# Row sums of the last eleven attention passes in three bursts, and the tail's units laid out anew

### Which function is being tuned?

```python
h   = (x - mu) * rsqrt(var + 1e-5) * ln_gamma + ln_beta
q, k, v = split(h @ w_qkv)                    # 16 heads of 64
attn = softmax(q @ k.T / 8)                   # 4096 keys
x = layernorm(x + (x + (attn @ v) @ w_out))
s = x @ Win                                   # 64 columns
g = einsum(relu(s[..., None] * W1 + b1), W2)  # 64 x 16 hidden
x = layernorm(x + (x + g @ Wout))
```

### What does the change do?

From pass 21 on a pass has three Z units instead of four: at steps 6, 12 and 16 of the pass, of 12, 12 and 8 key blocks, instead of 8 blocks at steps 4, 8, 12 and 16. That leaves 13 steps of each 16 for other units instead of 12. The same units of the tail, in the same order within each kind, are laid over these steps (117 places instead of 108). The tests for a step before a Z, which decide where weighing is put off, follow the new steps.

```diff
@@ -103,13 +103,13 @@
 
 def key_blocks(it, n):
 
-    own = OWN_SUMS[n] if it < SHARED else range(8 * n, 8 * n + 8)
+    own = OWN_SUMS[n] if it < SHARED else range(12 * n, min(12 * n + 12, NKT))
     return [NKT * it + kt for kt in own]
 
 
 def last_sums(it):
 
-    return 1 if it < SHARED else 3
+    return 1 if it < SHARED else 2
 
 
 def added(it):
@@ -117,23 +117,33 @@
     return (len(ADDED) - 1) * (it + 1)
 
 
+def sums_step(D):
+
+    if D <= BUSY:
+        return D % 8 == 0
+    return D % RUN in (0, 6, 12)
+
+
 def tail_units():
 
 
 
-    rows = """O0 -- O0, O0 -- O0, O0 -- O0, O0 O0 --,
-        O1 T0 T0, O1 -- O1, T0 T0 S0, H0 O1 H0, H0 O1 H0, H0 O1 H0, H0 H0 G0, F0 O1 F0,
-        F0 O1 F0, F0 -- F0, F0 T1 F0, T1 T1 T1, S1 H1 H1, H1 O2 H1, H1 O2 H1, H1 O2 H1,
-        G1 O2 F1, O2 F1 F1, O2 F1 F1, O2 F1 F1, O2 F1 --, T2 T2 --, -- T2 T2, S2 H2 H2,
-        H2 H2 H2, H2 H2 H2, G2 F2 F2, F2 F2 F2, F2 F2 P3, F2 P3 P3, P3 P3 P3, P3 P3 --"""
+    rows = """O0 -- O0 -- O0  -- O0 -- O0 --  O0 -- O0,
+        -- O0 T0 T0 O1  -- O1 -- O1 T0  T0 S0 H0,
+        O1 H0 H0 O1 H0  H0 O1 H0 H0 O1  H0 G0 F0,
+        O1 F0 F0 F0 --  F0 F0 F0 F0 T1  T1 T1 T1,
+        S1 H1 H1 O2 H1  H1 H1 O2 H1 H1  H1 G1 O2,
+        F1 O2 F1 F1 O2  F1 F1 O2 F1 F1  O2 F1 O2,
+        -- -- T2 T2 --  -- -- -- -- T2  T2 S2 H2,
+        H2 H2 H2 H2 H2  H2 H2 G2 F2 F2  F2 F2 F2,
+        F2 F2 F2 P3 P3  P3 P3 P3 P3 P3  P3 -- --"""
     u, count = {}, {}
-    for gap, row in enumerate(rows.split(",")):
-        for k, name in enumerate(row.split()):
-            if name == "--":
-                continue
-            n = count[name] = count.get(name, -1) + 1
-            part = (n // 2, n % 2) if name[0] in "OFP" else (n, 0)
-            u[TAIL0 + 4 * gap + 1 + k] = (name[0], int(name[1])) + part
+    slots = [D for D in range(TAIL0, TOTAL) if not sums_step(D)]
+    for D, name in zip(slots, rows.replace(",", " ").split()):
+        if name == "--":
+            continue
+        n = count[name] = count.get(name, -1) + 1
+        u[D] = (name[0], int(name[1])) + ((n // 2, n % 2) if name[0] in "OFP" else (n, 0))
     return u
 
 
@@ -178,8 +188,8 @@
         return UNITS[D]
     if D <= BUSY:
         return ("Z", (D - 8) // RUN, (D - 8) % RUN // 8) if D and D % 8 == 0 else None
-    if D % 4 == 0:
-        return ("Z", (D - 4) // RUN, (D - 4) % RUN // 4)
+    if sums_step(D):
+        return ("Z", (D - 1) // RUN, {6: 0, 12: 1, 0: 2}[D % RUN])
     return TAIL.get(D)
 
 
@@ -212,7 +222,7 @@
 
 def heavy(D):
 
-    return D >= TAIL0 and D % 4 != 0 and D in TAIL and TAIL[D][0] in "OSGP"
+    return D in TAIL and TAIL[D][0] in "OSGP"
 
 
 def weigh_steps():
@@ -220,9 +230,9 @@
     at, late = {}, []
     for D in range(1, TOTAL + 1):
         late += [2 * D - 2, 2 * D - 1]
-        if heavy(D) and len(late) == 2 and D % 4 != 3 and not heavy(D + 1):
+        if heavy(D) and len(late) == 2 and not sums_step(D + 1) and not heavy(D + 1):
             continue
-        n = 2 if len(late) == 4 and D % 4 and unit_at(D) is not None else 0
+        n = 2 if len(late) == 4 and not sums_step(D) and unit_at(D) is not None else 0
         at[D], late = (late[:n], late[n:]), []
     return at
 
@@ -1031,7 +1041,7 @@
                             finish(D // RUN - 1)
                         if D - 6 in MAXIMA:
                             negB(MAXIMA[D - 6])
-                    read_sums(NIT - 1, 3)
+                    read_sums(NIT - 1, 2)
                     pv_out(NIT - 1)
 
                     for h in range(2):
```

### What did one profiled run look like?

The page is one execution under the profiler, slowest core; times in us unless marked ns, Lnnn a source line. Parts: engine busy times, 40 slices in busy tenths (PEclk is TensorE's granted clock), DMA queues, the critical chain, the costliest instruction groups (busy, mean ns, idle before and its releaser), DMA issues.

```text
span 1243.1 us, 36814 instructions; the slowest of 8 cores (1232.8 to 1243.1 us)
## 1 busy us (share of the span) xinstructions
PE 1098.0 (88%) x14514; PEld 541.1 (44%) x14514; DVE 791.2 (64%) x1224; ACT 1130.4 (91%) x1216; POOL 145.1 (12%) x131
## 2 busy tenths in 40 slices
PE   1888999999999999999999999987899989988863
PEld 1565455445555544544554555431343323332331
DVE  6874776676776677777677677633454555654565
ACT  3677999999999999999999999999999999999953
POOL 3750000000000000000000000002221104213200
PEclk9998999999999999999999999999999999999986
DMA  8743003100300300400220000007402125235101
GB/s 236 237 127 94 3 11 78 38 11 12 104 11 12 104 3 12 104 11 11 33 82 11 12 11 11 12 2 161 96 10 80 53 87 161 78 130 161 44 35 68
DMA packets 50577, 79.53 MB, mean 64 GB/s; under 512 B 30444, under 2 KB 30700, under 8 KB 47336
## 3 DMA queue, kind: packets, MB, share of 16 engines
q0 software_dynamic: 14496, 49.30, 14.3%
q1 hardware_dynamic: 35624, 27.77, 8.3%
q10 hardware_dynamic: 288, 0.10, 0.0%
HBM read 64.71 MB, written 21.35 MB: 69 GB/s over the span
## 4 chain that ended last, share of the span: by engine, by line
PE 67%; ACT 14%; issue 11%; DVE 5%; DMA 2%; POOL 1%; DVEq 0%; ACTq 0%; SPq 0%; POOLq 0%
PE banks_ps L1443 18%; PE banks_ps L1468 13%; ACT PT_sb L1220 13%; PE banks_ps L1294 11%; PE banks_ps L1307 9%; PE banks_ps L1417 7%; PE banks_ps L1480 4%; DMA PT_sb<-x 2%; DVE kT_sb L800 1%; ACT xhq_sb L1127 1%; PE banks_ps L1425 1%; PE banks_ps L1520 1%; PE banks_ps L1445 1%; DVE zacc_sb L820 1%; DVE pvs_sb L848 1%
## 5 line engine op out<-in xcount | busy, mean ns | idle before, releaser
L1220 ACT ACTIVATE PT_sb<-banks_ps,negB_sb 128x1024 bf16<-128x1024 f32 x1024 | 1046.1, 1143 | 36.4 <-PE banks_ps L1445 34.5
L1468 PE MATMUL banks_ps<-PT_sb,v_sb 128*64 128x512 bf16 (+1 forms) x2476 | 313.8, 382 | 5.9 <-DVE pvs_sb L848 5.9
L841 DVE TENSOR_TENSOR attnT_sb<-attnT_sb,PT_sb 128x1024 f32<-128x1024 f32 x210 | 255.3, 1215 | 0.5
L1443 PE MATMUL banks_ps<-qT_sb,kT_sb 64*128 64x512 bf16 x768 | 231.1, 381 | 24.5 <-ACT PT_sb L1220 23.0
L1445 PE MATMUL banks_ps<-qT_sb,kT_sb 64*128 64x512 bf16 x768 | 232.6, 383 | 0.0
L1294 PE MATMUL banks_ps<-xhq_sb,wq_sb 128*64 128x256 bf16 (+1 forms) x2880 | 204.7, 285 | 14.8 <-DVE kT_sb L800 10.3
L1294 PEld LDWEIGHTS banks_ps<-xhq_sb,wq_sb 128*64 128x64 bf16 x2880 | 146.7, 110 | 99.2 <-issue 92.0
L1307 PE MATMUL banks_ps<-wq_sb,xhq_sb 128*64 128x128 bf16 x4096 | 135.9, 221 | 10.7 <-DVE v_sb L798 4.6
L1307 PEld LDWEIGHTS banks_ps<-wq_sb,xhq_sb 128*64 128x64 bf16 x4096 | 119.3, 110 | 56.1 <-issue 55.3
L1468 PEld LDWEIGHTS banks_ps<-PT_sb,v_sb 128*64 128x64 bf16 (+1 forms) x2476 | 104.1, 105 | 62.8 <-issue 36.5
L1443 PEld LDWEIGHTS banks_ps<-qT_sb,kT_sb 64*128 64x128 bf16 x768 | 44.2, 93 | 186.7 <-issue 186.4
(11 more groups left out here) (136 smaller groups left out, 892.5 us busy)
## 6 DMA issues: line engine op xcount, KB each, us to landing
PT_sb<-x SPq DMA_DIRECT2D x32, 512.0 KB, 6.6
xhq_sb<-x POOLq DMA_DIRECT2D x16, 512.0 KB, 6.1
zb_sb<-rd SPq DMA_DIRECT2D x62, 128.0 KB, 3.0
wq_sb<-wqkv POOLq DMA_DIRECT2D x24, 256.0 KB, 6.8
kv<-kT_sb POOLq DMA_DIRECT2D x6, 1024.0 KB, 10.1
kv<-v_sb POOLq DMA_DIRECT2D x6, 1024.0 KB, 12.5
kT_sb<-kv POOLq DMA_DIRECT2D x6, 1024.0 KB, 6.3
v_sb<-kv POOLq DMA_DIRECT2D x6, 1024.0 KB, 9.1
```

What stands on the lines that cost most here:

```text
L841: v.tensor_tensor(added_sums(it), added_sums(it), exps(i), op=ALU.add).then_inc(v_acc)
L1220: s.activation(out=PT_sb[:, (i % 16) * 1024:(i % 16) * 1024 + 1024], in_=score_ps[:, (i % 3) * 1024:(i % 3) * 1024 + 1024], func=AF.Exp, b ...
L1443: t.matmul(score_ps[:, o:o + 512], kT_sb[0:64, k0:k0 + 128], q[0:64, :], start=True, stop=True)
L1468: ins = t.matmul(pv_ps[c:c + w, :], v_sb[:, vc + c:vc + c + w], PT_sb[:, o:o + 512], start=a, stop=b, skip_group_check=True)
```

### How fast was the old version?

| what | before |
| --- | --- |
| time, median of 3 | 1242.69 us |
| profiled execution: its time / its span | 1244.65 us / 1243.1 us |
| spans of the 8 cores | 1232.8 to 1243.1 us |
| TensorE matmul (PE) busy | 1098.0 us, 88% |
| ScalarE (ACT) busy | 1130.4 us, 91% |
| VectorE (DVE) busy | 791.2 us, 64% |
| exponentials (L1220) | 1024 instructions, mean 1143 ns |
| granted TensorE clock, slowest core | 0.977 |

### Did it help?

Run time went up by 1.0%.

| | before | after |
| --- | --- | --- |
| time, median | 1244.18 us (4 runs, 1242.33 to 1245.92) | 1257.43 us (4 runs; 1256.84 us without the disturbed one, the other three 1255.79 to 1258.02) |
| ratio of after to before | | 1.0102, 95% interval 1.0076 to 1.0128 |
| spans of the 8 cores in the profiled execution | 1232.8 to 1243.1 us | 1244.8 to 1255.3 us |
| exponentials, waits for scores (page, slowest core) | 34.5 us | 48.2 us |

A forecast was written before the change was run, and what follows sets the result against it. ScalarE's exponentials were taken to set the pace, held up by TensorE only where its steps are too full. Gains of 2 and 2 us less 1 us lost gave about 3 us, or 1239.7 us, range 1234 to 1246.

The forecast's parts named there:

- The matmuls stay the same: TensorE's work over the whole kernel: the change leaves its matmuls as they were.
- A burst of 12: Row-sum unit Z of 12 key blocks on TensorE: should take about 1.5 us, where one of 16 matmuls takes 1.05.
- under 2 us of TensorE's time: Nine passes with three bursts for four: 4.05 us where four took 4.2, saving under 2 us of TensorE's time.
- the sum: Whole kernel: 2 + 2 - 1, about 3 us gained, or 1239.7 us.
- Spreading the first O units: First O units, 1.92 us each, over seven to sixteen steps instead of eight: about 1.9 us out of over 3 lost.
- The O1 units gain little: O1 units in the tail: little gain, since they move closer together; no size given.
- The 1 us to be lost at the P units: At the end, eight P units in a block with two bursts of 12, ten steps instead of twelve: 1 us lost.
- the last part stays as it is: End of the kernel: unchanged, since the last Z still holds 8 blocks.
- The strongest way to the other side: Nine unit-free steps from 464: half-clock bursts overrun, two or three more dips, 2 to 3 us stalls, about 1247 us; slower: 0.19.

### Why was the prediction wrong?

The change made the kernel 1.0% slower (ratio 1.0102, interval 1.0076 to 1.0128; 1257.43 us), where 1239.7 us, 3 us faster, was forecast within 1234 to 1246. The main cause is that TensorE's units at their new steps had to wait for VectorE and GpSimd, or met the low clock, so that ScalarE, which sets the pace, waited for scores. The largest piece is the first unit O2 (output projection of the third 512 queries): VectorE can read it only when GpSimd has added the bias to x, and at its new step it came before that. Put three steps later, with the rest of the change kept, it brought the ratio down to 1.0043 (1.0029 to 1.0057). The second piece is the bursts (row-sum units Z) of 12 key blocks in passes 21 and 22, which hold next to no other units. With these two passes put back to bursts of 8, and the rest kept, the ratio was 1.0056 (1.0035 to 1.0077), and with both undone 1.0025 (1.0007 to 1.0043).

On the slowest core after and the slowest before, the stretch from exponential 672 (the first of pass 21) to the last, 1023, took 389.1 and 373.4 us. Of the 15.6 us between them (before rounding) 3.5 came in passes 21 and 22, 0.6 in the next 32 exponentials, 6.1 in the 32 around the first O2, and the rest, 5.4, spread over the tail. The spans of the two cores differ by 12.2 us and not by 15.6. The slowest core after had reached exponential 672 2.1 us earlier, which is a difference between cores and executions, and its last part took 54.0 us instead of 55.4.

Point by point:

- "The matmuls stay the same" was right (TensorE busy 1098.0 and 1099.8 us). A burst of 12 was put at 1.5 us and took 1.48.
- Fewer bursts were to save "under 2 us of TensorE's time", and the sum took 2. By the prediction's own figures, 4.05 us a pass in place of 4.2, it is 1.4 us over nine passes. This term failed also in its sign. The saved time lies in steps that had room, while a step with a burst of 12 has none: from the start of its scores to the next scores it lasts 2.38 to 2.49 us, where a step with a burst of 8 took 1.95 to 2.15 us before, and two exponentials take 2.02 us. With the new bursts and nearly the old order of units, 96 exponentials in passes 24 to 26 took 102.5 us in place of 100.7 and 96 later ones 102.0 in place of 100.7, medians of the cores. The bursts cost this, apart from two units a pass moved by one step; that it is the overrun of their steps which adds up is argued from the steps' length, not tried by itself.
- Spreading the first O units (output projection of the first 512 queries) over more steps was to take about 1.9 us out, and did: in their 32 exponentials the cores without a long wait took 34.0 to 34.6 us instead of 36.4. "The O1 units gain little" was too kind. The three passes in which most of them lie took 103.3 us instead of 100.7; 1.8 of the 2.6 us came with the bursts, as the point above shows, and 0.8 with the new places. Counted by the unit in the step, on cores that the low clock did not meet there, the time beyond 2.02 us a step in these passes was 1.7 us in steps with a burst against 0.5 before, and 3.2 us in steps with an O unit against 0.9 (ten such units against eight). The largest losses, 1.1 us for a pair of steps, lie where an O1 stands right ahead of a burst of 12. The count is rough, since an overrun shows only when ScalarE's stock of scores is used up, and moving only these pairs was not tried.
- The 1 us to be lost at the P units (output projection of the last 512 queries) was lost, 35.8 instead of 34.6 us. But "the last part stays as it is" missed: what follows the last exponential took 54.0 us instead of 55.4, so the end of the kernel as a whole lost nothing.
- The step left out of the sum altogether was that a unit's place is also a deadline for VectorE and GpSimd. The first O2 stood two steps earlier and the end of the first stored tile two steps later. GpSimd's chain (store, load, store, load, a pass's end, additions) finished its first addition 3.6 us after TensorE had made O2. VectorE waited 5.98 us and TensorE 3.44 us; ScalarE waited 4.11 us, and 2.47 us more when the next burst of 12 met the low clock that followed. In the median core these 32 exponentials took 38.0 us instead of 33.2; with O2 three steps later they took 33.7 us on all eight cores.
- The strongest way to the other side was named as bursts of 12 at half clock, two or three dips with stalls of 2 to 3 us, because of nine steps without a unit from step 464. The layout has seven such steps there, not nine. The mechanism was right, the place and the chance were not. It hit passes 21 and 22, at a wait of 1.64 us for each burst hit, three times on the three slowest cores (2.75 us for a burst with the granted clock at 0.50, 1.48 us at full clock). In the pass from step 465 one dip cost the two slowest cores about 1 us.
- Not foreseen either: with no burst at step 360, VectorE is free earlier, and GpSimd's loads of x start 3.9 us earlier (62.8 instead of 66.7 us behind exponential 672, medians). Their additions then meet VectorE's. On the slowest core, whose slow bursts had held VectorE back as well, VectorE's four additions took 8.94 us instead of 4.62 and ScalarE waited 3.05 us. The slow bursts are not needed for it: one core had this wait, 4.06 us long, without any. With VectorE's additions four steps earlier they took 4.7 us and the wait was gone, even on the cores with all three slow bursts.

How the undone parts add up: in the kernel with both undone, the median columns from exponential 736 on are 34.2, 104.0, 33.7, 102.8 and 35.8 us, together 310.4 before rounding. Before they are 36.4, 100.7, 33.2, 100.7 and 34.6, together 305.5. Some 5 us are left, after 2.2 us of gain: mostly the full steps of the tail, and about 0.7 of it dips of the clock (cores without one took 103.3 instead of 104.0). The last part gives 1.7 us back (53.7 instead of 55.4) and passes 21 and 22 0.3, which leaves about 3 us, as much as the time shows (1248.31 against 1245.17 us).

### What carries over to other kernels?

When units of a schedule change places, list for each moved unit what other engines must have ready by then and from which step their chain starts; here a distance cut from 11 steps to 7 cost more than the change could gain. Compare each step's work with the step's budget, not the sum of all with the total: a larger burst in fewer steps saves TensorE's time and still delays the engine that sets the pace. The metric is the slowest core, so read all cores: the slow bursts in full were on three of the eight and the collision of VectorE with GpSimd on four, and the slowest core had both.

### What did the runs show of the hardware?

Additions of 128x1024 f32 with both operands in SBUF took 1.15 us each on VectorE alone (four in 4.62 us). With two of GpSimd's of the same kind beside them, two of the four took 3.38 and 3.37 us, and GpSimd's own two took 5.64 us together instead of 4.67. The Trainium skill, "SBUF — State Buffer", section "SBUF: two separate sides", says that the second port pair is an exclusive lock between VectorE and GpSimd, taken by a VectorE operation with two SBUF inputs when GpSimd reads SBUF, and that the other blocks for the whole instruction. The trace agrees: each of the two held additions lost some 2.2 us, close to the 2.35 us of one GpSimd addition, and the other two lost nothing. On two other cores the loss fell on the two VectorE instructions behind the additions (2.85 us instead of 0.68, and 2.38 us instead of 0.48).

The granted clock of TensorE fell to half, 1.2 GHz, for some 3 us at a time in passes in which ScalarE set the pace and TensorE was 6.0 to 7.7 us of 10 busy. A dip that fell on a burst made it slow: 24 matmuls took 2.75 us instead of 1.48, 16 matmuls 1.90 instead of 1.05. Which cores it hit differed from kernel to kernel and from core to core of one execution, with the same program on all; what decides that is left open.
